# A graph attention stage: ScalarE scales finished features in PSUM, VectorE masks more units

### Which function is being tuned?

```python
conv = jnp.einsum('nd,hdf->hnf', x, kernels)
a_self = jnp.einsum('hnf,hf->hn', conv, att_kernels[:, :F])
a_neigh = jnp.einsum('hnf,hf->hn', conv, att_kernels[:, F:])
scores = jax.nn.elu(a_self[:, :, None] + a_neigh[:, None, :], alpha=1.0)
mask = jnp.exp(adj * NEG_BIG) * NEG_BIG
p = jax.nn.softmax(scores + mask[None, :, :], axis=-1)
out = jnp.einsum('hnm,hmf->hnf', p, conv)
# then: x = layernorm(x + out), and three more layers
```

### What does the change do?

ScalarE multiplies an ended block's features by the reciprocals in PSUM, in eight activations of 128x64 for each head, four after each of two units (7 and 8 for head 0, 11 and 12 for head 1). VectorE only adds them, except for the last block, which stays as it was. In blocks 1 to 3 VectorE masks the first half of head 1's piece in every 8th unit, before in every 16th. The steps that follow an ended block come up to three units later.

```diff
--- before.py
+++ after.py
@@ -54,9 +54,10 @@
     HL = 1024.0
     EPS = 1e-5
     NORM, POWER = 5, 3
-    POWER_AT = 15
-
-    SUMS_AT, BACK_AT, TAKE_AT, STATS_AT, NORMALISE_AT = 2, (2, 4, 7), (5, 7, 10), 13, 18
+    POWER_AT = 17
+
+    SUMS_AT, BACK_AT, TAKE_AT, STATS_AT, NORMALISE_AT = 2, (2, 4, 8), (5, 9, 13), 15, 20
+    SPREAD_AT = 7, 11
     EAT_AT, SCALE_AT = 3, (4, 8)
 
     CASTS = 1, 1, 2, 2, 2, 2, 2, 4, 4, 4, 4, 4
@@ -238,7 +239,7 @@
 
         def cuts(n):
 
-            return (0, 1) if n % (4 if n < NT else 16) == 3 else (0,)
+            return (0, 1) if n % (4 if n < NT else 8) == 3 else (0,)
 
         CUTS = [sum(len(cuts(k)) for k in range(n)) for n in range(UNITS)]
 
@@ -688,6 +689,19 @@
                         act.wait_ge(pv_done, STOPS[g])
                     nc.scalar.activation(oT[:, k, :], ps[:, 4 + k, :], ACT.Copy).then_inc(acc_copied, 1)
 
+
+            def spread(g, h, i0):
+
+                act.wait_ge(back_made, BACKS * g + h + 2)
+                act.wait_ge(back_taken, BACKS * g + 1)
+                for i in range(i0, i0 + 2):
+                    for c in range(ROUNDS):
+                        sums = ps[:, BACK, (i * ROUNDS + c) * F:(i * ROUNDS + c + 1) * F]
+                        t = c * GT + i
+                        last = nc.scalar.activation(sums, sums, ACT.Copy, scale=rden[:, h, t:t + 1])
+                if i0:
+                    last.then_inc(scaled, 1)
+
             def normalise(chain, steps, normed, nth, high, parts, t0, tiles, piece=None, at=0):
 
 
@@ -735,6 +749,9 @@
                 for g in range(BLOCKS - 1):
                     if n == STOPS[g] + SUMS_AT:
                         sums(g)
+                    for h in range(HEADS):
+                        if n - STOPS[g] - SPREAD_AT[h] in (0, 1):
+                            spread(g, h, 2 * (n - STOPS[g] - SPREAD_AT[h]))
                     k = n - STOPS[g] - NORMALISE_AT
                     if 0 <= k <= LT // 2:
                         finish(g, k)
@@ -959,8 +976,10 @@
                     return
                 h = k - 1
                 sums = ps[:, bank, :].rearrange("p (i c f) -> p c i f", i=GT, c=ROUNDS)
-                nc.vector.tensor_tensor(sums, sums, rden[:, h, :].rearrange("p (c i) -> p c i", c=ROUNDS).unsqueeze(3)
-                                        .broadcast_to([P, ROUNDS, GT, F]), ALU.mult).then_inc(scaled, 1)
+                if g == BLOCKS - 1:
+                    shares = rden[:, h, :].rearrange("p (c i) -> p c i", c=ROUNDS)
+                    nc.vector.tensor_tensor(sums, sums, shares.unsqueeze(3).broadcast_to([P, ROUNDS, GT, F]), ALU.mult
+                                            ).then_inc(scaled, 1)
                 nodes = xn[:, g * BT:(g + 1) * BT, h * F:(h + 1) * F].rearrange("p (c i) f -> p c i f", c=ROUNDS)
                 dve.wait_ge(scaled, HEADS * g + k)
                 nc.vector.tensor_tensor(nodes, nodes, sums, ALU.add).then_inc(back_taken, 1)
```

### Where does the old version spend its time?

One profiled execution on the slowest core, in us unless ns is written; L12 is line 12 of the kernel. 1 busy time (PEld: TensorE's weight loads), 2 busy tenths in 40 slices (PEclk: granted clock), 3 DMA queues, 4 the chain that ended last, 5 costly groups with the idle time before them and its releaser, 6 DMA issues.

```text
span 868.2 us, 12205 instructions
## 1 busy us (share of the span) xinstructions
PE 786.5 (91%) x4542; PEld 341.4 (39%) x4542; DVE 526.6 (61%) x913; ACT 462.1 (53%) x661; POOL 458.3 (53%) x332
## 2 busy tenths in 40 slices
PE   6589898988899889898899999999999999999982
PEld 5111221211122112221115888875555554444442
DVE  4799999999999999999997243331121120000017
ACT  2778888769887698877981231212221322221244
POOL 1799999999999999998993110101001010000002
PEclk9899999999999999999999999999999999999996
DMA  9748989999789782620000465657575574674402
GB/s 161 87 66 137 102 99 112 117 154 144 77 168 95 112 108 49 166 52 1 1 1 13 120 172 135 158 135 155 104 172 114 115 172 100 117 174 98 97 0 97
DMA packets 249987, 92.40 MB, mean 106 GB/s; under 512 B 199312, under 2 KB 244048, under 8 KB 249936
## 3 DMA queue, kind: packets, MB, share of 16 engines
q1 hardware_dynamic: 236848, 74.75, 37.8%
q0 software_dynamic: 12672, 16.78, 21.1%
q10 hardware_dynamic: 416, 0.20, 0.1%
HBM read 89.59 MB, written 18.91 MB: 125 GB/s over the span
## 4 chain that ended last, share of the span: by engine, by line
PE 44%; DVE 33%; ACT 10%; issue 7%; POOL 2%; DMA 2%; POOLq 0%; DVEq 0%; SPq 0%; ACTq 0%
PE ps L580 25%; DVE xring L913 23%; PE ps L523 13%; DVE ps L906 8%; ACT ps L677 8%; DMA xn<-in_x 2%; POOL xring L389 1%; ACT xn L701 1%; PE ps L615 1%; PE ps L616 1%; PE ps L601 1%; PE ps L602 1%; PE ps L590 1%; DVE st L928 1%; POOL xring L421 1%
## 5 line engine op out<-in xcount | busy, mean ns | idle before, releaser
L389 POOL TENSOR_TENSOR xring<-xring,mring 128x512 f32<-128x512 f32 (+1 forms) x256 | 399.8, 1597 | 8.2 <-DVE xring L913 7.5
L677 ACT ACTIVATE ps<-ea_row,e_bias,sc 128x512 f32<-128x512 f32 (+1 forms) x398 | 339.4, 892 | 73.7 <-DVE xring L913 73.4
L913 DVE SCALAR_TENSOR_TENSOR xring<-ea_row,floor_r,ps 128x1024 f32<-128x1024 f32 x256 | 317.7, 1278 | 6.5 <-DVE ps L906 1.0
L483 PE MATMUL ps<-xring,convx 128*64 128x512 f32 x1024 | 256.1, 622 | 51.4 <-POOL xring L389 47.2
L483 PEld LDWEIGHTS ps<-xring,convx 128*64 128x64 f32 x1024 | 63.7, 138 | 233.5 <-POOL xring L389 133.6
L376 POOL TENSOR_TENSOR rstd<-var,minus_half 128x4 f32<-128x4 f32 (+1 forms) x20 | 22.7, 1135 | 229.1 <-DVE var L935 229.1
L491 PE MATMUL ps<-xring,eb 128*32 128x512 f32 x1024 | 137.9, 611 | 0.0
L523 PE MATMUL ps<-parts_a,stream 128*128 128x257 f16 x1024 | 114.2, 274 | 0.9 <-DVE parts_a L943 0.9
L580 PE MATMUL ps<-stream,ea_row 128*128 128x512 fp8e4 x512 | 113.0, 379 | 0.0
L580 PE MATMUL ps<-stream,parts_a 128*128 128x512 fp8e4 x512 | 113.0, 379 | 0.0
L523 PEld LDWEIGHTS ps<-parts_a,stream 128*128 128x128 fp8e4 x1024 | 99.8, 98 | 15.3 <-DVE parts_a L943 1.2
(11 more groups left out here) (111 smaller groups left out, 374.2 us busy)
## 6 DMA issues: line engine op xcount, KB each, us to landing
stream<-adj SPq DMA_DIRECT2D x7, 2048.0 KB, 10.3
adj<-in_adj POOLq DMA_DIRECT2D x10, 1024.0 KB, 17.5
adj<-in_adj POOLq DMA_DIRECT2D x10, 512.0 KB, 12.5
ea_row<-a_rows SPq DMA_DIRECT2D x6, 512.0 KB, 5.5
xn<-in_x SPq DMA_DIRECT2D x4, 512.0 KB, 9.1
out<-xn SPq DMA_DIRECT2D x8, 256.0 KB, 2.1
stream<-adj SPq DMA_DIRECT2D x1, 1536.0 KB, 7.6
adj<-in_adj POOLq DMA_DIRECT2D x4, 256.0 KB, 15.3
```

Of the source, the lines that this page charges most:

```text
L389: nc.gpsimd.tensor_tensor(rest, rest, mask_of(n, cols), ALU.mult).then_inc(p_made, 1)
L483: last = nc.tensor.matmul(ps[c * F:(c + 1) * F, 4 + h, :], convx[:, u, h, :], xring[:, n % XB, r * GW:(r + 1) * GW], start=u == 0, stop=u ...
L677: nc.scalar.activation(e_half(h)[:, c0:c1], ea_row[:, b % 2, h, c0:c1], ACT.Exp, bias=e_bias[:, h, u:u + 1], scale=sc[:, h, u:u + 1]).then ...
L913: nc.vector.scalar_tensor_tensor(out=xring[:, n % XB, h * BW:(h + 1) * BW], in0=ea_row[:, b % 2, h, :], scalar=floor_r[:, h, u:u + 1], in1 ...
```

### What were the times without the change?

| what | value |
|---|---|
| median of 3 runs | 870.52 us (869.73 to 871.98) |
| profiled execution: its time / its span | 869.99 us / 868.2 us |
| mean granted clock of TensorE | 0.976 |
| busy, share of the span: PE, DVE, ACT, POOL | 91%, 61%, 53%, 53% |
| busy in 300 to 350 us: PE, DVE, ACT, POOL | 45.67, 48.97, 44.53, 49.80 us of 50 |
| GpSimd's multiplication by the mask, 130 to 440 us | 2137 ns for 128x1024, 1163 ns for 128x512 |
| VectorE's combination of a unit and a head | 1278 ns |

### What was expected?

VectorE was taken as the bound in blocks 1 to 3. 870.5 + 7.4 (copy stalls) - 1 (GpSimd's lag) = 876.9 us, set to 875.5 us as copies may be cheaper; range 870.0 to 881.0 us.

### Did it help?

Change in run time: +0.16%.

The changed kernel takes 872.77 us (median of 20 runs, 871.71 to 873.12), the kernel before in the same runs 871.48 us (869.14 to 872.57): ratio 1.0016, 95% interval 1.001 to 1.0022. It is slower by about 1.3 us; I had forecast 875.5 us.

What follows compares the result with a forecast made beforehand.

Steps and rivals of the forecast that it cites:

- VectorE is the bound, GpSimd never holds it back: Blocks 1 to 3: VectorE works without a gap and sets the end; GpSimd, nearly as full, waits only for it, 5.8 us.
- The swap costs VectorE nothing: Blocks 1 to 3: VectorE loses six divisions of 692 ns and gains six masks of 692 ns, nothing in sum.
- A small copy costs 0.33 us, a pair of units stalls VectorE by 1.24 us, six times, 7.4 us: ScalarE's 64-column copies: 2.64 us a pair of units against its slack, 1.24 us stall on VectorE, 7.4 us in all.
- 1.4 us of slack: ScalarE's room in a pair of units with copies, counted as 1.0 + 0.3 + about 0.1 us.
- The case that I had named for the other side: Small copies cost 0.18 us each, all eight fit ScalarE's slack, only GpSimd's gain is left: 869.5 us.
- The normalisation loses the slack of the mask in unit 19: as much as head 1's copies gain: ScalarE: unit 11's new mask gives slack back; normalisation, moved from units 18 to 20, loses the same from unit 19's mask.
- GpSimd ends 1 us less behind: End of attention: GpSimd's last saved half mask, four units before the end, takes 1 us off its lag when VectorE stops.

### Why was the prediction wrong by its size, and where it held?

The prediction said slower, 875.5 us; the change measured 872.77 us against 871.48, 1.3 us slower where 5 were forecast.

**Main cause of the outcome.** VectorE sets the pace of the attention, and the change gives it back what it takes: in each of blocks 1 to 3 two divisions of 0.74 us leave it and two masks of 0.73 us come. Each block still grew by 0.53 us, 1.6 us in all, since VectorE waits longer for ScalarE: 0.26 us in the units with ScalarE's new small copies and 0.25 us in those where it normalises, which lost the mask that had given it time. GpSimd's 4 us less work shortened nothing. Runs show each part: the additional masks by themselves, put into the kernel before, cost 3.4 us (874.86 against 871.5), though GpSimd had 5.8 us less to multiply; doubling ScalarE's small copies cost 8.1 us; with the normalisation moved to units that hold a mask again, blocks were 0.25 us shorter.

**"VectorE is the bound, GpSimd never holds it back."** The first half held: GpSimd's waits for VectorE rose from 5.8 to 10.9 us. The second half held within the blocks of the two kernels compared, but it isn't true of every kernel near them. (And VectorE did not work quite without a gap before: in each block it lost 0.5 us to ScalarE's normalisation.) With the division moved but the old masks kept, the kernel took 871.97 us instead of about 869.4 (872.77 less 3.4), since in one block of the traced execution a VectorE operation of 128x8 took 2.94 us instead of 0.23, until GpSimd's run of multiplications ended. With that operation and its neighbour on ScalarE the same kernel took 868.06 us, ratio 0.997 to before. So the additional masks may do one thing, keep GpSimd close enough behind VectorE to leave gaps, and they don't pay for it: with them the kernel took 872.77 us, without them 871.97, a difference within the noise. Masks together with the small steps on ScalarE were not run. The page SBUF — State Buffer of the Trainium skill, section "SBUF: two separate sides", states that VectorE and GpSimd share a pair of ports under an exclusive lock, taken by VectorE in its two-port modes or with two SBUF inputs. The trace agrees in kind, for the 128x8 step with one SBUF input (2.94 us) and for the 16-bit steps with two (3.1 to 4.65 us in place of 1.22). That page has the loser wait for the other's one instruction; here VectorE waited 2.94 us, longer than GpSimd's longest single multiplication (2.14 us), over the rest of one and the whole of the next, and the measurement decides.

**"The swap costs VectorE nothing."** Right: 1.48 us less and 1.46 us more in a block.

**"A small copy costs 0.33 us, a pair of units stalls VectorE by 1.24 us, six times, 7.4 us."** This step failed, and it is the largest: a copy of 128x64 with one scale per partition takes 0.20 us from start to start. Put into the same formula, 8 x 0.20 less 1.4 us of slack gives 0.2 us, and 0.26 us was measured for head 0. Head 1 has no stall, because the new mask in unit 11 gives ScalarE slack just there: with the old masks its units lost 0.27 us in blocks 2 and 3. That was my other miss, as I had set this slack against the normalisation only. In all the copies cost about 0.8 us (0.26 in each block), not 7.4. The case that I had named for the other side, 0.18 us a copy and 869.5 us, had the price nearly right; its time was missed because the 1 us of gain at GpSimd didn't reach the end, and the copies and the normalisation cost 0.8 us each. I took the price from activations of 128 columns that have both a scale and a bias per partition, 0.38 us. The page ScalarE: Activation LUTs of the Trainium skill, section "What ACT_TABLE_LOAD costs", states 186 ns + 0.833 ns an element, 93 ns more for each operand per partition and 93 ns of overlap with the next: an estimate of 0.39 us for those activations, as the trace has it, and 0.24 us for the small copy, against 0.20 measured. By that estimate the stall would have been 0.5 us a pair and 3.1 us in all, still too much, but less than half of mine.

**"The normalisation loses the slack of the mask in unit 19: as much as head 1's copies gain."** The mechanism is right, and the two sizes are near each other, 0.25 us a block lost here and 0.27 us gained there: with the normalisation moved onto the mask of unit 27 its stall came back to the 0.5 us of before.

**"GpSimd ends 1 us less behind."** Its lag behind VectorE was 2.5 us before the last unit, 0.9 less than before the change (3.4), as counted. But in the last unit it rose to 3.56, against 3.48 before: GpSimd's last multiplication and VectorE's 16-bit steps held each other up. With these steps put behind it the multiplication took 2.1 us instead of 3.1, and TensorE ended the attention 0.96 us sooner. The gain was there and was lost in one unit.

What stays open: why the kernel before scatters from 869.1 to 872.6 us where the changed one has 871.7 to 873.1. Each kernel has one trace, but the eight traces show two places outside the change that differ by nearly that much together: unit 4 of block 0 (3.42 to 4.64 us), and the last 30 us of the kernel, 2.1 us longer where the granted clock fell to 1.2 GHz for 7 us near 840 us than where it stayed at 2.4 GHz. A held VectorE operation in some executions would fit too; the one profile of the kernel before has none within its blocks. For the same reason differences of 1 us between medians are read here from the blocks and not from the times.

### What carries over to other kernels?

In this kernel, work moved between two full engines was priced by the one that sets the period; relief of the other was worth nothing, unless it kept it out of the first one's way. Before you pay for relief, look for single small operations whose duration jumps (0.23 to 2.94 us): moving two such operations brought 3.9 us here, more than rebalancing. Price a small instruction by one with the same operands, from start to start, and compare slack and load unit by unit, since a stall of 0.2 us in a period of 3.12 prints no idle time.

### What did the runs show of the hardware?

- Some VectorE operations on SBUF alone and GpSimd's multiplications hold each other up, and a row shows it as a longer duration and not as a wait. The first 16-bit step behind the attention (128x1024, float16 out, two SBUF inputs) took 4.65 us in place of 1.22 in the kernel before, where GpSimd had two more multiplications at hand:

```profile
L943 DVE SCALAR_TENSOR_TENSOR parts_a<-xn,parts_a x3: 1216/1219/4650, 458.9 to 473.6; 128x1024 f16<-128x1024 f32 x3
```

After the change the first such step came in between two multiplications, and then it was GpSimd's last that took 3.12 us in place of 2.15.
- Others are not held. VectorE's statistics (BATCH_NORM_STATS2, 128x128, SBUF alone, one input) took 274 to 289 ns wholly inside a multiplication of GpSimd, 152 times in the eight traces, and 273 to 297 ns with no multiplication running. VectorE's combinations, whose second input lies in PSUM, kept 1278 ns beside a GpSimd without gaps.
- ScalarE's activations overlap: 274 ns long, 196 ns from start to start for a 128x64 copy in PSUM with a scale per partition, and the same 0.19 to 0.20 us when every second one writes to SBUF instead.
